# Query parts stored block by block, and the first maxima sent ahead of a wait

### What is the reference?

```python
x = x + _L0_xattn_ref(_layernorm(x), ctx, ctx, mask_int, w_q, b_q, w_k, b_k, w_v, b_v, w_o, b_o)
x = x + _L0_ffn_ref(_layernorm(x), Wg, W1, W2, W3)          # top 2 of 8 experts
x = x + _L1_xattn_ref(_layernorm(x), ctx, ctx, mask_f32, wo_w, wo_b)
x = x + _L1_ffn_ref(_layernorm(x), w_gate, w_up, w_down)    # FP4 operands
# in both attentions, for each batch and head (16 features of a head):
#   scores = q @ k.T (+ mask); weights = softmax(scores); ctx = weights @ v; then ctx @ w_o.T + b_o
```

### What was edited?

The DRAM tensor `query_parts` gets the block of 512 tokens as its first dimension, and the three accesses follow it: the store of a block, the load of the first two blocks and the load of four heads of a later block. A row of 512 tokens of one head and one feature is 1 KB in both layouts. Before, the rows of neighbouring heads were 8 KB apart in DRAM; after, they touch, so that what one partition of `QS` receives is one stretch of 16 KB (`load_first_queries`) or of 4 KB (`load_queries`). Apart from that SyncE's wait for the stores of the last two blocks moves behind the first `store_max`.

```diff
@@ make_queries: store
-                e.dma_start(query_parts[c, :, m * 8:(m + 1) * 8, n * BLK:(n + 1) * BLK].rearrange("d h t -> h d t"),
+                e.dma_start(query_parts[n, c, :, m * 8:(m + 1) * 8, :].rearrange("d h t -> h d t"),
                             parts[:, n % 2, c, m, :]).then_inc(stored[n % 2], 16)
@@ attention
         def load_first_queries(e, n):
             for r, parts in RUNS:
                 e.dma_start(QS[r * DK:(r + parts) * DK, n, :, :],
-                            query_parts[0:parts].rearrange("c d h t -> (c d) h t")[:, :, n * BLK:(n + 1) * BLK]
+                            query_parts[n, 0:parts].rearrange("c d h t -> (c d) h t")
                             ).then_inc(q_first[n], 16)

         def load_queries(e, n, k, g):
             for r, parts in RUNS:
                 e.dma_start(QS[r * DK:(r + parts) * DK, k, 4 * g:4 * g + 4, :],
-                            query_parts[0:parts].rearrange("c d h t -> (c d) h t")[:, 4 * g:4 * g + 4,
-                                                                                  n * BLK:(n + 1) * BLK]
+                            query_parts[n, 0:parts].rearrange("c d h t -> (c d) h t")[:, 4 * g:4 * g + 4, :]
                             ).then_inc(q_loaded[k][g], 16)
@@ attention, SyncE
             for n in range(5, NB):
                 q_store(e, n)
-            for n in (NB - 2, NB - 1):
-                q_wait_stored(e, n)
...
             store_max(0, 0)
+            for n in (NB - 2, NB - 1):
+                q_wait_stored(e, n)
@@ xattn_ffn_kernel
-        query_parts = dram("query_parts", (3, DK, H, TOK), BF16)
+        query_parts = dram("query_parts", (NB, 3, DK, H, BLK), BF16)
```

### Where does the old version spend its time?

The page is one execution under the profiler, slowest core; times in us unless marked ns, Lnnn a source line. Parts: engine busy times, 40 slices in busy tenths (PEclk is TensorE's granted clock), DMA queues, the critical chain, the costliest instruction groups (busy, mean ns, idle before and its releaser), DMA issues. The chain is left out here.

```text
span 1496.0 us, 26604 instructions
## 1 busy us (share of the span) xinstructions
PE 1251.9 (84%) x7225; PEld 921.9 (62%) x7249; DVE 987.8 (66%) x3809; ACT 716.1 (48%) x1321; POOL 529.2 (35%) x545
## 2 busy tenths in 40 slices
PE   5756999997554999999999622599999959999998
PEld 3323555546543888888888511245555458999997
DVE  6365888825496555555555252688888279999995
ACT  4435888874105233332233143388888744444442
POOL 5342354420033444544445332213343303233231
PEclk9977999996586999999999955599999979999998
DMA  7847534202912332233323268434441000000000
GB/s 213 152 157 201 121 93 118 57 2 93 313 52 76 51 51 49 49 50 52 53 49 49 36 182 172 113 87 97 99 101 40 2 1 12 18 19 19 15 19 18
DMA packets 121166, 117.80 MB, mean 79 GB/s; under 512 B 23492, under 2 KB 110444, under 8 KB 121068
## 3 DMA queue, kind: packets, MB, share of 16 engines
q1 hardware_dynamic: 104256, 96.17, 24.4%
q0 software_dynamic: 13824, 18.88, 7.7%
q10 hardware_dynamic: 2988, 1.58, 0.5%
HBM read 78.42 MB, written 37.39 MB: 77 GB/s over the span
## 5 line engine op out<-in xcount | busy, mean ns | idle before, releaser
L1094 DVE CUSTOM_DVE_ANT_0 a_PS<-a_PS,a_raw 128x154 f32<-128x154 f32 x1024 | 291.9, 349 | 92.9 <-PE a_PS L812 90.9
L1061 ACT ACTIVATE a_E<-a_PS 128x512 f32<-128x512 f32 x320 | 188.7, 592 | 52.2 <-PE a_PS L851 31.4
L812 PEld LDWEIGHTS a_PS<-a_K,a_QS 96*128 96x128 bf16 x1024 | 85.0, 104 | 163.8 <-DVE a_rmax L1094 85.7
L812 PE MATMUL a_PS<-a_K,a_QS 96*128 96x154 bf16 x1024 | 143.0, 248 | 37.0 <-DVE a_rmax L1094 26.1
L1690 POOL DMA_INDIRECT acc_dram<-e_y,e_row_out x72 | 114.0, 1583 | 168.8 <-DVE e_y L1824 160.1
L1094 DVE DVE_READ_ACCUMULATOR2_ANT a_rmax<- 128x1 f32 x1024 | 143.7, 140 | 0.0
L1752 PE MATMUL e_yp<-m_W,e_hidT 128*128 x576 | 136.4, 380 | 0.8 <-ACT e_hidT L1787 0.8
L1752 PEld LDWEIGHTS e_yp<-m_W,e_hidT 128*128 128x128 f32 x576 | 103.9, 190 | 12.3 <-issue 1.2
L1733 PE MATMUL e_h<-e_W1high,e_xgT 128*128 x288 | 109.3, 420 | 1.0 <-DVE e_xgT L1810 1.0
L1733 PE MATMUL e_h<-e_W2high,e_xgT 128*128 x288 | 102.5, 397 | 6.8 <-DVE e_W2low L1804 6.8
L1787 ACT ACTIVATE e_hidT<-e_ht 128x512 f32<-128x512 f32 x72 | 43.0, 598 | 129.0 <-PE e_ht L1743 129.0
(11 more groups left out here) (270 smaller groups left out, 2925.2 us busy)
## 6 DMA issues: line engine op xcount, KB each, us to landing
query_parts<-a_parts SPq DMA_DIRECT2D x96, 128.0 KB
a_QS<-query_parts SPq DMA_DIRECT2D x48, 192.0 KB, 2.9
a_QS<-query_parts SPq DMA_DIRECT2D x48, 128.0 KB, 2.9
a_raw<-in_mask SPq DMA_DIRECT2D x14, 308.0 KB, 4.4
X<-in_x SPq DMA_DIRECT2D x4, 1024.0 KB, 11.5
W<-in_w1T SPq DMA_DIRECT2D x8, 512.0 KB, 7.7
xn_dram<-r_xn SPq DMA_DIRECT2D x8, 512.0 KB, 3.0
m_W<-in_w2T SPq DMA_DIRECT2D x8, 512.0 KB, 10.2
```

What stands on the lines that cost most here:

```text
L812: mm = e.matmul(S1[:, v % 2, i * SK:(i + 1) * SK], QS[0:ROWS, k, h, t * P:(t + 1) * P], K[0:ROWS, b % 2, h, :], start=(i == 0), stop=True, ...
L1061: e.activation(E[:, g % 2, j + 1, :], S2[:, G % 3, :], ACT.Exp).then_inc(exp_done, 1)
L1094: mx = e.tensor_tensor_reduce(s, s, M1[:, k, t, :], 1.0, -3e38, ALU.add, ALU.max, rmax[:, k, t, h:h + 1])
```

### How fast was the old version?

| | before |
| --- | --- |
| median of 3 runs | 1496.04 us (1493.7 to 1500.88) |
| the profiled execution's own time | 1497.83 us |
| its span | 1496.0 us |
| granted TensorE clock, mean over the span | 0.898 of full speed |
| TensorE, VectorE, ScalarE, GpSimd busy | 84%, 66%, 48%, 35% |
| mean DMA rate over the span | 79 GB/s |

### What was predicted before the run?

The DMA queue was taken to end last in each attention's query stage. Four cycles at 3.5 us (14 us) plus 6 us from earlier maxima made 20 us off 1496: 1476 us, 8 in 10 between 1461 and 1491.

### Faster or slower?

Run time stayed within half a per cent, down by 0.34%.

| | before | after |
| --- | --- | --- |
| median | 1495.32 us (18 runs, 1490.97 to 1501.03) | 1489.76 us (18 runs, 1483.74 to 1496.79) |
| ratio to before | | 0.9966, 95% interval 0.9951 to 0.9980 |
| span of the profiled execution | 1496.0 us | 1489.5 us |
| packets of all DMAs | 121,166 | 101,583 |

The kernel became 0.34% faster, 5.6 us of the 20 us that were forecast (3.0 to 7.3 us by the interval). The page after shows the same picture in slices: clock, busy share of the DMA engines and rate.

What follows compares the result with a forecast made beforehand.

Steps and rivals of the forecast that it cites:

- the sum of 20 us: Whole kernel: 14 us from four load and store cycles plus 6 us from earlier maxima, off 1496 us.
- load and store together would come near the 215 GB/s of the large store: Query stage, first blocks: 2.3 MB at the rate of X's store take about 11 us; 3.5 us less a cycle taken.
- The way to the other side: First-block loads: 16 KB stretches spread worse over DMA engines, 4 us longer in four cycles, 1506 us; over 0.5% slower: 0.07.
- what a cycle saves shifts everything behind it: Query stages of both attentions: 3.5 us saved in each of four cycles moves all later work, 14 us.
- the loads of later blocks run beside a busy TensorE: Query loads after the first two blocks: hidden behind TensorE's work, so their new layout gives nothing.
- maxima sent without the wait land some 3 us sooner in each attention: End of query stage: SyncE sends maxima right behind the last stores, first scores some 3 us earlier, 6 us in two attentions.

### Why was the prediction wrong?

It forecast 1476 us with a chance of 0.80 for more than 0.5% faster, and 0.13 for what came. The time was 1489.76 us, 0.34% faster (interval 0.20 to 0.49%), at the slow end of the range of 1461 to 1491 us. The direction held; the sum of 20 us came out at 5.6 us. **The main cause of the measured outcome: the new rows hardly made the loads faster (the last of three landed 11.3 us after its issue instead of 11.4), and in the first attention nothing that was won was kept (the next layer began 312.2 us after its first store, 311.2 before), so that the gain comes from the second attention alone.** There the first scores came 4.35 us sooner after the first store in the profiled pair, 1.7 us from two load and store cycles and the rest from the earlier maxima. Another 2.1 us of that pair's difference come from the clock, as said below.

- **That load and store together would come near the 215 GB/s of the large store, taken as 3.5 us less in each of four cycles.** This step failed, and it was 14 of the 20 us. The cycles became 0.6 to 1.0 us shorter, 3.2 us together. The row size was not what slowed the load: with rows of 16 KB instead of 1 KB the whole load took 12.15 us instead of 12.73, and most of that came from the loads being issued 0.5 us sooner; reading as many bytes from another tensor changed nothing either (a cycle of 15.9 us). The comparison could have said so, since the large store has rows of 1 KB too and reaches its rate with them. What it has more of is partitions: it moves 128 at once, while these loads write 48, 32 and 16, one behind the other. With loads of 16 partitions only, the rate was about 130 GB/s. With one load of all 96 partitions from another tensor, as many bytes in rows of 16 KB, and the queries of the first two blocks left out, the cycle fell to 12.7 us. The Trainium skill states in "SBUF — State Buffer", section "Door 1: The DMA port swizzle", that the bandwidth of a DMA depends on how many of the 16 SBUF ports its partitions reach; by its table 16 partitions in a row reach four, at 104 GB/s for 1 MiB. The 130 GB/s here are of that order but higher, and no run here separates ports, partitions and the number of loads. The way to the other side that the prediction named, loads 4 us longer with stretches of 16 KB, did not come either.
- **That what a cycle saves shifts everything behind it, in four cycles of two attentions.** This failed in the first attention, for both halves of the change. Its first scores started 3.6 us sooner after the first store, and then TensorE waited 13.68 us instead of 8.68 us for the queries of the third block. These lie in SyncE's one queue behind 4 MB of expert weights and were sent for no sooner (98.15 us after the first store, 97.68 before), and the time at which TensorE went on moved from 104.4 to 104.6 us. With the weights sent for behind those queries the wait was gone and the kernel took 1481.24 us. The prediction had said that the loads of later blocks run beside a busy TensorE; this one did not, and its 8.68 us stood in the trace before. The step is not wrong everywhere: with the one load of 96 partitions the weights and the queries were sent 6 to 7 us sooner too, and the next layer began 305.1 us after the first store.
- **That maxima sent without the wait land some 3 us sooner in each attention.** The size was right: with this half alone the first scores came 2.7 and 2.6 us sooner. In the traces only the second attention kept it; the time with this half alone, 0.08% faster, cannot be told from nothing.
- **Not in the prediction: the clock.** From the first scores to the second sending of maxima the second attention took 22.61 us before and 20.52 us after, because the granted clock rose from 0.50 to 1.00 sooner after the scores began. This is 2.1 us of the profiled pair's difference and not clearly a part of the change: the kernel with the weights sent later, which has the whole change, took 22.56 us there, while the one with the new layout alone took 20.51 us and the one with one load of 96 partitions 20.53 us. In the eight traces the rise lies either about 4 us behind the first scores (20.5 us, four traces) or 8.5 to 10 us behind them (22.1 to 22.8 us, four traces). Which of the two appears was not settled, so for the pair it is luck.

The parts were also timed alone, as ratios to the kernel before: the layout gave 0.9973 (0.9956 to 0.9990), the earlier maxima 0.9992 (0.9974 to 1.0010). Together that is about the change's 0.9966, but these intervals do not divide it finely; the division above is read from the traces.

### What carries over to other kernels?

Before larger rows are expected to speed up a load, take its rate from a DMA with the same number of partitions, and look at how the pieces share out the partitions: here three loads that each write a part took 2.8 us longer a cycle than one load that writes all. And when work in front of a fixed queue becomes faster, find the next transfer that the engine will want and what stands ahead of it in the queue: if that is a bulk prefetch and is not itself sent sooner, as here, it takes the gain back in full.

### What was not expected of the hardware?

A store whose DRAM side is 8 groups of 16 rows keeps only eight of the 16 DMA engines busy. In one cycle after the change the trace has, for three loads and six stores, 96 packets of under 512 bytes, and the busy share of the 16 engines falls to about half while the stores run behind the loads:

```profile
DMA  0096796999655995599999942345555555441000
...
DMA packets 960, 2.36 MB, mean 147 GB/s; under 512 B 96, under 2 KB 864, under 8 KB 864
```

The 96 are 16 for each load and 8 for each store. With 128 equal rows it was 192 for twelve DMAs, 16 each, and the stores of a block alone landed 4.2 us after their first issue instead of 6.7. The Trainium skill says the same in "DMA: Bandwidth & Descriptors", section "Why a DMA increments its semaphore by 16 and not by 1": a DMA uses the largest number of engines up to 16 that divides the slowest dimension of both sides, and each engine posts its own count. In a cycle with loads it cost 1.8 us: behind the last load the stores took 3.3 us on eight engines and 1.5 us on 16. That could not be seen in the cycle, which stayed at 16.1 us, because the loads of that kernel, six of 16 partitions, took 14.6 us instead of 12.15.
